# Attention phase: a later copy of the output sums, and one empty slot every second head in the ring of search banks

**Profiler page.** The page is one execution under the profiler, slowest core; times in us unless marked ns, Lnnn a source line. Parts: engine busy times, 40 slices in busy tenths (PEclk is TensorE's granted clock), DMA queues, the critical chain, the costliest instruction groups (busy, mean ns, idle before and its releaser), DMA issues. The chain is left out here.

```text
span 1295.9 us, 26288 instructions
## 1 busy us (share of the span) xinstructions
PE 1127.3 (87%) x7841; PEld 566.0 (44%) x7841; DVE 968.2 (75%) x1859; ACT 714.0 (55%) x1338; POOL 146.4 (11%) x254
## 2 busy tenths in 40 slices
PE   4899998997857678999998999989999989999843
PEld 2787887886625451333332333323333323333232
DVE  3634554646476646999997999979999979999855
ACT  1434343442212213777776777867877767787600
POOL 2231221411101101000000000000000000000042
PEclk9999998998667865999998999999999989999966
DMA  4030104040350624234223224411432321343201
GB/s 125 2 106 1 35 1 75 2 54 6 68 93 1 104 13 53 20 38 39 20 22 39 25 22 33 40 25 17 39 29 21 30 40 16 26 38 31 43 5 32
DMA packets 189167, 46.28 MB, mean 36 GB/s; under 512 B 172374, under 2 KB 185846, under 8 KB 189028
## 3 DMA queue, kind: packets, MB, share of 16 engines
q1 hardware_dynamic: 189028, 44.53, 26.9%
HBM read 37.45 MB, written 7.05 MB: 34 GB/s over the span
## 5 line engine op out<-in xcount | busy, mean ns | idle before, releaser
L1726 DVE TENSOR_REDUCE mxp<-ps 128x1 f32<-128x512 f32 x1048 | 657.7, 683 | 61.3 <-PE ps L1587 56.8
L1708 ACT ACTIVATE prob<-ps 128x512 f32<-128x512 f32 x1024 | 532.4, 605 | 125.2 <-PE ps L1608 125.2
L1650 PE MATMUL ps<-prob,vh 128*32 128x512 f32 x2048 | 276.2, 612 | 0.0
L1587 PE MATMUL ps<-kb,qb 64*128 64x512 bf16 x524 | 204.7, 391 | 16.6 <-DVE nmT L1732 8.4
L1602 PE MATMUL ps<-qs,ks 64*128 64x512 bf16 x514 | 199.3, 388 | 14.1 <-ACT prob L1708 14.1
L1587 PE MATMUL ps<-ks,qs 64*128 64x512 bf16 x524 | 204.4, 390 | 0.4 <-DVE mxp L1726 0.4
L1601 PE MATMUL ps<-qb,kb 64*128 64x512 bf16 x514 | 196.3, 382 | 2.9
L1608 PE MATMUL ps<-qb,kb 33*128 33x512 bf16 x514 | 197.4, 384 | 0.0
L1607 PE MATMUL ps<-qs,ks 33*128 33x512 bf16 x514 | 196.9, 383 | 0.0
L1587 PEld LDWEIGHTS ps<-kb,qb 64*128 64x128 bf16 x524 | 48.8, 93 | 267.4 <-DVE mxp L1726 208.7
L1194 ACT COPY lv<-ps 128x512 f32<-128x512 f32 (+1 forms) x96 | 52.7, 551 | 75.0 <-PE ps L601 74.6
(11 more groups left out here) (277 smaller groups left out, 1348.0 us busy)
## 6 DMA issues: line engine op xcount, KB each, us to landing
qb<-qk_parts SPq DMA_DIRECT2D x162, 32.0 KB
kb<-qk_parts SPq DMA_DIRECT2D x162, 32.0 KB
qs<-qk_parts SPq DMA_DIRECT2D x162, 32.0 KB
ks<-qk_parts SPq DMA_DIRECT2D x162, 32.0 KB
toeplitz<-rel_table SPq DMA_DIRECT2D x16, 320.0 KB, 5.2
qk_parts<-qkparts SPq DMA_DIRECT2D x16, 192.0 KB, 3.0
w1e<-in_ffn_w SPq DMA_DIRECT2D x8, 176.0 KB, 2.8
w3e<-in_ffn_w SPq DMA_DIRECT2D x8, 176.0 KB, 2.9
```

The costliest lines, as they stand in the source:

```text
L1587: return mm(ps[:, bank, :], queries[buf][rows, f * P:(f + 1) * P], keys[buf][rows, k0:k0 + 512], start=True, stop=True)
L1650: ins = mm(ps[32 * n:32 * n + VW, OB, :], vh[:, j, kt, :], prob[:, v % RING, n, :], start=(v % HV == 0), stop=(v % HV == HV - 1))
L1708: nc.scalar.activation(prob[:, u // QUAD % RING, u % QUAD, :], ps[:, EB + (j * NU + u) % ER, :], ACT.Exp).then_inc(*act_s.ends(f"e{j}.{u}"))
L1726: return v.tensor_reduce(mxp[:, h % 2, f, k:k + 1], ps[:, bank, :], AX.X, ALU.max)
```

**Timings so far.**

| what | us |
|---|---|
| time, median of 3 runs (lowest, highest) | 1295.43 (1292.44, 1296.65) |
| the profiled execution's own time | 1297.69 |
| its span | 1295.9 |
| TensorE (PE) busy | 1127.3 (87%) |
| VectorE (DVE) busy | 968.2 (75%) |
| ScalarE (ACT) busy | 714.0 (55%) |
| L1726 DVE, largest of 512, 1048 times | 657.7, 683 ns each |
| L1708 ACT, exponential, 1024 times | 532.4, 605 ns each |
| L1587 PE waits for DVE nmT L1732 (in all) | 8.4 |
| busy in the stretch 910 to 960 us | PE 48.80, DVE 47.77, ACT 39.04 of 50.00 |

**Task.**

```python
q = x @ Wq.T + bq; k = x @ Wk.T + bk; v = x @ Wv.T + bv
qm = q.reshape(d_batch * NB_HEADS, q_len, d_head)     # d_head = 8
km = k.reshape(d_batch * NB_HEADS, q_len, d_head)
vm = v.reshape(d_batch * NB_HEADS, q_len, d_head)
att = jnp.einsum('nqd,nkd->nqk', qm, km)
att = jax.nn.softmax(att, axis=-1)
...
att_out = jnp.einsum('nqk,nkd->nqd', att + batch_pos, vm)
```

**Modification.** The copy of the first half's sums is issued behind unit 35 of a head in place of unit 33, that of the second half behind unit 3 of the next head in place of unit 1. The search ring had two empty slots per head, right behind the turned maxima in step 21; now it has one in the odd heads alone, behind step 15 (`LAST` is 19), and none behind the turned maxima. The slots of a turn go from 276 to 270. Nothing else differs.

```diff
     LAST = NS - 1 - AHEAD
     TURN = LAST + 2
     RING = 4
-    FETCH = (NU // 2 + 1, 1)
+    FETCH = (NU // 2 + 3, 3)
     OUT = (NS // 2 + 2, 2)
+    SKIP = LAST - 4
     NTURN = NT // HPT
...
         for s in SR:
             names += [f"ma{j}.{s}", f"mb{j}.{s}"]
-            names += [f"mT{j}", f"skip{j}a", f"skip{j}b"] if s == TURN else []
+            names += [f"mT{j}"] if s == TURN else []
+            names += [f"skip{j}"] if s == SKIP and j % 2 else []
             names += [f"oT{j}{half}" for half in range(2) if s == OUT[half]]
         return names
```

**Forecast.** VectorE's reductions were taken to bound the attention phase, TensorE hardly faster. Savings of 16.5 and 7.7 us sum to 24: 1295.4 - 24 is 1271, set at 1273 us as some wait may return; range 1267 to 1284.

**Outcome.** The edit saved 2.5% of the run time.

The changed kernel takes 1262.89 us (median of 4, 1261.65 to 1267.45) against 1296.04 us for the kernel before in the same comparison: 33 us less, ratio 0.9745 with a 95% interval of 0.9718 to 0.9771. The profiled execution has a span of 1265.7 us. Its loop begins 3.9 us later than in the profile before (493.75 against 489.87 us). TensorE's granted clock in the stage ahead of it was 0.86 against 0.89, but no run shows that this is the reason: over the seven profiles of this case the start varies from 487.7 to 493.8 us with clocks of 0.86 to 0.90, and not in the same order.

The account below looks back on a forecast made before the run.

Parts of the forecast that it names:

- Main cause: Copy of output sums in the attention phase: moving it two units later gives back 0.59 us about 28 times, 16.5 us.
- Second part, the ring: Search behind the turned maxima: without the two empty slots it needs a bank read earlier, saving 16 x 0.48 = 7.7 us.
- The single empty slot in every second head is free: Search ring, every second head: one slot shortens it by a bank briefly, but TensorE arrives late anyway; priced at nothing.
- The copy falls into ScalarE's idle 0.42 us: ScalarE between groups of four: products are done, the copy fits the 0.42 us idle; about 0.1 us over meets slack.
- A delay of TensorE reaches VectorE: Attention phase: TensorE is hardly faster than VectorE, so its delay reaches VectorE at once; no separate size.
- VectorE alone sets the pace: Attention phase: VectorE's largest-value reductions, back to back at about 0.62 us each, set the pace.
- each wait was priced by VectorE's idle column: VectorE's waits in a head: 0.59 us per copy and 0.48 us per turned maxima, together 24 of 48.6 us.
- the copies at a turn's start: Turn starts in the attention loop: four copies left out of the credit because the restart hides their 0.59 us.
- The way to a slower end: Attention heads: following groups stay late and the shortened ring adds 0.6 us per half, 19 us; about 1307 us, slower 0.03.

**Why the prediction had the cause right and the size too small.**

The prediction forecast 24 us less from removed waits, and 1273 us; the loop lost 34 us and the kernel took 1262.89 us.

**Main cause.** Most of the 33 us came from moving ScalarE's copy of the output sums behind the fourth exponential of a group. With the copy moved and the ring's slots left as they were, the kernel took 1269.74 us against 1295.44, and a head of 43.47 us fell to 41.85. Where it was, ScalarE waited 0.89 us for the value products and then copied for 0.59 us, so the next exponential was 1.5 us late. TensorE's score matmuls wait for those exponentials to free their banks and all its later work stands behind them in order. With the new slots and the copy one unit later than before in place of two, the next exponential was 1.0 us late, each copy cost 0.32 us (a head of 41.93 us against 41.28) and the kernel took 1275.63 us against 1297.58. With the copy at the new place but made twice it was 0.45 us late and that cost nothing (head 41.28 us, time 1262.28 us against 1262.89 with one copy). So about 0.7 us of lateness is absorbed (1.0 less 0.32, and 1.5 less 0.81), and at both points beyond it the rest is lost in full.

TensorE's timeline in the kernel before shows the step from one set of value products to the next, 895.77 - 892.47 = 3.30 us:

```profile
892.47 1.07 PE L1650 MATMUL ps<-prob,vh 128*32 128x512 f32 x8
...
894.74 0.39 PE L1602 MATMUL ps<-qs,ks 64*128 64x512 bf16 x1 [0.24 <-ACT prob L1708]
...
895.77 1.07 PE L1650 MATMUL ps<-prob,vh 128*32 128x512 f32 x8
```

and in the kernel after, over the same two steps, 922.76 - 920.27 = 2.49 us, the same distance as between two groups of exponentials with no copy between them:

```profile
920.27 1.07 PE L1652 MATMUL ps<-prob,vh 128*32 128x512 f32 x8
...
922.76 1.06 PE L1652 MATMUL ps<-prob,vh 128*32 128x512 f32 x8
```

The difference is 0.81 us, what a head lost per copy. The idle entry on TensorE's own row (0.24 us) shows less than a third of it.

**Second part, the ring: right.** The first search behind the turned maxima had to wait for the bank in which they lay, until VectorE had copied them. With the ring's slots changed and the copy left at its old place the kernel took 1286.58 us against 1295.44, 0.56 us per head. It is the two empty slots in a row that cost, not what is read from the bank: with the late copy and two empty slots behind step 15 of each head instead, the same wait of 0.48 us appeared there, a head took 41.75 us against 41.28, and the kernel 1273.19 us.

**The single empty slot in every second head is free: right.** In the changed kernel VectorE copies the turned maxima of one turn's four heads at 888.53, 929.81, 971.09 and 1012.37 us. The first and third interval hold the empty slot and the second does not, and all are 41.28 us.

**The copy falls into ScalarE's idle 0.42 us: right.** The wait before it is gone, and the next group starts 2.48 us behind the last.

**A delay of TensorE reaches VectorE: right; VectorE alone sets the pace: doubtful.** What VectorE lost per copy is the 0.81 us by which TensorE's step was longer. In undisturbed steps the trace reads as if both engines held the pace (last section); the sum did not hang on it.

**The step that failed: each wait was priced by VectorE's idle column.** The prediction took 0.59 us per copy and 0.48 us per turned maxima from that column, 24 us in sum, and added 2 us for wait that might return elsewhere. The idle that went is near what it said: VectorE's waits for searches fell from 48.6 us (560 to 1210 us) to 24.3 us (560 to 1180 us), and over the whole phase from 56.8 to 30.4 us. No head inside a turn shows any wait that came back. But the loop as a whole lost 34 us. The bookkeeping of the whole loop closes: VectorE's busy time fell by 676.22 - 672.13 = 4.1 us, and its time outside busy instructions by 29.9 us. Some 26 us of the latter are the listed waits; the other 3.5 us must have been in gaps that the views do not list. So the idle column missed two things:
- Consecutive reductions overlap. One is recorded as 0.68 us, while the next starts 0.60 us behind it when nothing holds it. A wait like those at the copies ends that overlap: it costs its idle and about 0.08 us more, and that shows as busy time.
- The reductions just before the listed wait at a copy were already late, by about 0.14 us, merged into their group without an entry: 26 of them took 16.33 us, where 26 take 16.19 us after the change.

Together that is 0.81 us per copy where 0.59 was listed, and 0.56 us for the ring where 0.48 was listed. Over the 12 heads inside turns it makes 12 x 2.19 = 26.3 us where the prediction had 12 x 1.66 = 19.9. The listed idle is not always too small: the two empty slots behind step 15 showed 0.48 us and cost 0.47.

**A second, smaller miss: the copies at a turn's start.** The prediction left out four of them as hidden by the restart of the loop. The loop's first head and the three that hold a restart lost 7.4 us together (from 50.7, 50.8, 50.6 and 50.5 us to 49.8, 48.2, 49.1 and 48.1), where it had 4.3. With the copy moved and the ring's slots left alone, the three heads with a restart lost 1.5, 1.8 and 1.8 us, about what two copies cost elsewhere (1.62), and the first head lost 0.9 us. So the restarts hid next to nothing, and only the loop's first head may have hidden one copy. The heads with a restart differ by about a microsecond among themselves, so this share is not settled more finely.

**The way to a slower end, by groups that stay late behind the moved copy and a new wait in the shortened ring, did not come.** No group stayed late behind the moved copy, and the shortened ring added no wait.

Of the overlap of consecutive reductions the Trainium skill says the same in "Perfetto Trace Analysis", section "Optimizing Scalar/DVE Operations": a VectorE or ScalarE instruction has a fixed overhead for reaching its data, and its profiled latency holds more of it than the time for which the engine is busy, because the half that is the write acknowledgement overlaps with the next instruction. This trace agrees that the recorded time is the longer one: 0.68 us recorded, 0.60 us from start to start. The same page, section "Optimization Strategy", tells readers to find the gaps on the engine that they optimize. Here the gaps found the causes and undersized them by about a quarter (1.66 us listed per head, 2.19 us gained).

**What to carry to other kernels.**

Price a repeated disturbance by the distance between the same two instructions in a disturbed and an undisturbed period (here 3.30 against 2.49 us on TensorE, or 18.22 against 17.40 us for 28 reductions on VectorE), not by the idle entry next to it. Where instructions of an engine overlap, the entry need not be the price: here 0.59 us stood for 0.81, 0.48 for 0.56, and in one place 0.48 for 0.47. Place an eviction that waits for a producer where its engine has its regular pause and the producer has finished. Measure how much lateness such an engine may have: here 0.45 us cost nothing, and of 1.0 and 1.5 us all but about 0.7 was lost. In this ring of three banks, two slots passed over in a row made the next write wait for the latest reader at both places where they were tried.

**What was not expected of the hardware.**

VectorE does not seem to set the pace of the undisturbed steps alone, although it was busy 47.8 of 50 us. In the loop's lead-in, with searches only, 24 reductions took 14.44 us, which is 0.598 us each from start to start (less the last one's 0.69 us, over 23):

```profile
490.41 14.44 DVE L1726 TENSOR_REDUCE mxp<-ps 128x1 f32<-128x512 f32 x24 [0.26 <-PE ps L1587]
```

In the loop 28 take 17.40 us, which is 0.619 us each. As the trace reads, TensorE and VectorE hold each other there: before the second search of an odd step TensorE's weight load waits 0.19 us for a bank that VectorE is reading, then come about 1.0 us of value products (eight matmuls, at 920.27 us in the timeline above), and VectorE's reductions go on with no listed wait. In the undisturbed 17.31 us from 949.35 us on, TensorE is busy for 17.31 us and VectorE for 17.29.

```profile
919.95 0.09 PEld L1589 LDWEIGHTS ps<-ks,qs 64*128 64x128 bf16 x1 [0.19 <-DVE mxp L1728]
919.95 0.39 PE L1589 MATMUL ps<-ks,qs 64*128 64x512 bf16 x1
```

No run here changed that loop, so this stays a reading of the trace.
